# A bias store on another queue, a new order of transposes, row pieces of the query weights, and the last combines one by one

## The edit

The store of the bias row goes from the sync queue, after step 9 of the shared stage, to ScalarE's queue after step 27. In a step that passes two token tiles, the h transpose is issued after the first. One folded piece is stored every second step instead of in each, and the wait that guards its memory moves from weight chunk 20 to 26. The query weights come in four row pieces instead of four column pieces (the key weights in two), and TensorE transposes them row by row. The products of the first stage use other banks in another order, and the last three tiles of attention are combined one by one.

```diff
-            bank_of = list(range(2 * KC)) + [4, 6, 7, 0, 1, 2, 3, 4]
+            bank_of = list(range(2 * KC)) + [4, 0, 1, 2, 6, 7, 4, 3]
+            rows_before = (0, 1, 2, 3, 0, 0, 0, 4)
...
-                for n in range(KC):
-                    cols = slice(n * P, (n + 1) * P)
-                    sp.dma_start(w_qkv[:, :, cols], q_rows[:, :, cols]).then_inc(q_loaded[n], 16)
+                for k in range(KC):
+                    sp.dma_start(w_qkv[:, k, 0:D], qkv[k * P:(k + 1) * P, 0:D]).then_inc(q_loaded[k], 16)
...
-                elif i == 2 * KC:
-                    sp.wait_ge(bias_made, 2)
-                    sp.dma_start(bias_row.rearrange("(c p) -> p c", p=P), bias_v[:, :],
-                                 allow_slow_non_contiguous=True).then_inc(bias_stored, 16)
+
+            def store_bias(act):
+                act.wait_ge(bias_made, 2)
+                act.dma_start(bias_row.rearrange("(c p) -> p c", p=P), bias_v[:, :],
+                              allow_slow_non_contiguous=True).then_inc(bias_stored, 16)
...
+                def turn_row(m, k):
+                    pe.wait_ge(q_loaded[k] if m == 0 else k_loaded[k // 2], 16)
+                    for n in range(KC):
+                        part = pe.transpose(banks[m * KC + n][:, k * P:(k + 1) * P],
                                             w_qkv[:, k, m * D + n * P:m * D + (n + 1) * P], ident)
+                        if k == KC - 1:
+                            part.then_inc(group_done, 1)
...
+                    def pass_x(t):
+                        if t > 1:
+                            turn_x(t)
+                            store_x16(sp, t)
+                        if t + 2 < NT:
+                            load_x(t + 2)
...
-                        for t in routed_in(s):
-                            if t > 1:
-                                turn_x(t)
-                                store_x16(sp, t)
-                            if t + 2 < NT:
-                                load_x(t + 2)
+                        for t in routed_in(s)[:1]:
+                            pass_x(t)
...
                         if s > 0:
                             turn_h(2 * s - 1)
+                        for t in routed_in(s)[1:]:
+                            pass_x(t)
...
-                        if s > 0:
-                            store_fold(sp, s - 1)
+                        if s % 2 == 1:
+                            store_fold(sp, s // 2)
...
+                        if s == LATE + 1:
+                            store_bias(act)
...
-                    combine_first(NT - 3)
-                    combine_first(NT - 2)
-                    combine(NT - 3)
-                    combine_first(NT - 1)
-                    combine(NT - 2)
-                    combine(NT - 1)
+                    for t in range(NT - 3, NT):
+                        combine_first(t)
+                        combine(t)
```

More of the change, by code:

```diff
@@ L349, in fold_programs @@
             groups = (turns + [("split_v", 2, k) for k in range(KC)] + products[:1]
-                      + [("split_o", 0, k) for k in range(KC)] + products[1:])
-            bank_of = list(range(2 * KC)) + [4, 6, 7, 0, 1, 2, 3, 4]
+                      + [("split_o", 0, k) for k in range(KC)] + products[1:5] + products[7:] + products[5:7])
+            bank_of = list(range(2 * KC)) + [4, 0, 1, 2, 6, 7, 4, 3]
+            rows_before = (0, 1, 2, 3, 0, 0, 0, 4)
             def made(kind, m, n):
@@ L376, in sync @@
                 q_rows = qkv.rearrange("(c p) n -> p c n", p=P)
-                for n in range(KC):
-                    cols = slice(n * P, (n + 1) * P)
-                    sp.dma_start(w_qkv[:, :, cols], q_rows[:, :, cols]).then_inc(q_loaded[n], 16)
+                for k in range(KC):
+                    sp.dma_start(w_qkv[:, k, 0:D], qkv[k * P:(k + 1) * P, 0:D]).then_inc(q_loaded[k], 16)
                 for i in range(2):
-                    cols = slice(D + i * D // 2, D + (i + 1) * D // 2)
-                    sp.dma_start(w_qkv[:, :, cols], q_rows[:, :, cols]).then_inc(k_loaded[i], 16)
+                    rows = slice(i * KC // 2, (i + 1) * KC // 2)
+                    sp.dma_start(w_qkv[:, rows, D:2 * D], q_rows[:, rows, D:2 * D]).then_inc(k_loaded[i], 16)
                 sp.dma_start(xb[0], X_FLAT[0:P, :]).then_inc(x_loaded[0], 16)
@@ L452, in tensor @@
             def tensor(pe):
[L453 to L456, removed]
+                def turn_row(m, k):
+                    pe.wait_ge(q_loaded[k] if m == 0 else k_loaded[k // 2], 16)
+                    for n in range(KC):
+                        part = pe.transpose(banks[m * KC + n][:, k * P:(k + 1) * P],
                                             w_qkv[:, k, m * D + n * P:m * D + (n + 1) * P], ident)
-                    last.then_inc(group_done, 1)
+                        if k == KC - 1:
+                            part.then_inc(group_done, 1)
                 def turn_small():
@@ L473, in product @@
                         pe.wait_ge(v_moved[n // 2], 32)
-                    if KC - 1 <= q < 2 * KC - 1:
-                        pe.wait_ge(ab_done, q - KC + 2)
-                    if q == 2 * KC - 1:
+                    wait(pe, ab_done, rows_before[q])
+                    if q == 6:
                         pe.wait_ge(lo_done, made("product", 0, 0))
@@ L518, in tensor @@
                 for m in range(2):
-                    for n in range(KC):
-                        turn(m, n)
+                    for k in range(KC):
+                        turn_row(m, k)
                 for n in range(KC):
@@ L532, in banks_free @@
             def banks_free(pe, b):
-                pe.wait_ge(lo_done, made("product", 1, 0) if b == 0 else made("product", 1, 2))
+                pe.wait_ge(lo_done, (made("product", 0, 2), made("product", 1, 3), made("product", 1, 2))[b])
             def scalar(act):
@@ L580, in scalar @@
                 keep_x_high(1)
+                split_hi(act, 2)
+                split_hi(act, 3)
+                high("product", 1, 3)
                 high("product", 1, 1)
                 high("product", 1, 2)
-                split_hi(act, 2)
-                high("product", 1, 3)
-                split_hi(act, 3)
             def vector(dve):
@@ L637, in vector @@
                         low("turn", m, n)
+                beta_row(0)
                 stats(dve, 0)
+                beta_row(1)
                 for k in range(KC):
@@ L641, in vector @@
                 split_small()
-                beta_row(0)
+                beta_row(2)
                 normalise(dve, 0)
-                beta_row(1)
                 low("product", 0, 0)
@@ L647, in vector @@
                     low("split_o", 0, k)
-                beta_row(2)
+                beta_row(3)
                 low("product", 0, 1)
-                beta_row(3)
                 low("product", 0, 2)
@@ L653, in vector @@
                 low("product", 0, 3)
+                split_ab()
                 low("product", 1, 0)
-                split_ab()
                 split_lo(dve, 0)
@@ L658, in vector @@
                 split_lo(dve, 1)
+                split_lo(dve, 2)
+                split_lo(dve, 3)
+                low("product", 1, 3)
                 low("product", 1, 1)
                 low("product", 1, 2)
-                split_lo(dve, 2)
-                low("product", 1, 3)
-                split_lo(dve, 3)
                 keep_bias()
-            return sync, store_piece, gpsimd, tensor, banks_free, scalar, vector
+            return sync, store_piece, store_bias, gpsimd, tensor, banks_free, scalar, vector
         def gate_up(pe, xt, weights, g_bank, u_bank, g_width=H, u_at=H):
@@ L738, in expert_stages @@
         def expert_stages(fold):
-            fold_sync, store_fold, fold_gpsimd, fold_tensor, fold_banks_free, fold_scalar, fold_vector = fold
+            fold_sync, store_fold, store_bias, fold_gpsimd, fold_tensor, fold_banks_free, fold_scalar, fold_vector = fold
             assert NT == KC * E and KC == 4 and HC == 3 and NS == 2
@@ L1293, in _ @@
                                 if s == 1:
+                                    fold_banks_free(pe, 2)
                                     pe.wait_ge(shared_lo, IN_SPLITS + 2 * (b + 1))
@@ L1365, in in_high @@
                     def in_high(i):
-                        if i == 20:
+                        if i == 26:
                             act.wait_ge(fold_stored, 2 * KC * 16)
```

## What the kernel has to compute

```python
xn = layernorm(x)                                   # x: 4 x 1024 x 512
x_norm = layernorm(xn) * gamma + beta
q, k, v = x_norm @ Wq, x_norm @ Wk, x_norm @ Wv     # 512 x 512 each
s = softmax(causal(q @ k.T / sqrt(512))) @ v @ o_proj + xn
g = silu(mixture(xn))        # 8 experts, best 2 of each token, and a shared expert of 2 x 352
out = x + s * g
```

## Where the time went without the edit

| what | value |
|---|---|
| time, median of 3 runs (lowest to highest) | 1178.71 us (1176.1 to 1180.24) |
| the profiled execution: its time, its span | 1181.12 us, 1179.4 us |
| TensorE matmuls (PE) busy | 1145.7 us, 97% |
| VectorE (DVE), ScalarE (ACT), GpSimd (POOL) busy | 566.9, 471.0, 422.5 us |
| DMA, mean over the span | 178 GB/s |

### One profiled run, no edit

The page is one execution under the profiler, slowest core; times in us unless marked ns, Lnnn a source line. Parts: engine busy times, 40 slices in busy tenths (PEclk is TensorE's granted clock), DMA queues, the critical chain, the costliest instruction groups (busy, mean ns, idle before and its releaser), DMA issues. The chain is left out here.

```text
span 1179.4 us, 21143 instructions
## 1 busy us (share of the span) xinstructions
PE 1145.7 (97%) x6608; PEld 630.4 (53%) x6609; DVE 566.9 (48%) x1168; ACT 471.0 (40%) x824; POOL 422.5 (36%) x659
## 2 busy tenths in 40 slices
PE   8999979999999999999999999999999999999996
PEld 5555545555555555555555555554454454454442
DVE  6866656576648521121221221221377477477475
ACT  5543423444423222232232232233655645645652
POOL 2262323332200122222222222221764764754753
PEclk8999989999999999999999999999999999999998
DMA  9888987899733589988899787786766776665363
GB/s 283 219 203 223 253 164 198 191 223 240 191 78 80 102 155 201 204 200 203 204 206 190 176 177 177 182 176 172 139 161 192 159 166 185 161 165 165 116 157 93
DMA packets 371458, 210.22 MB, mean 178 GB/s; under 512 B 308912, under 2 KB 322232, under 8 KB 371392
## 3 DMA queue, kind: packets, MB, share of 16 engines
q1 hardware_dynamic: 360560, 173.68, 63.9%
q0 software_dynamic: 10800, 35.69, 11.9%
q10 hardware_dynamic: 32, 0.02, 0.0%
HBM read 89.31 MB, written 46.01 MB: 115 GB/s over the span
## 5 line engine op out<-in xcount | busy, mean ns | idle before, releaser
L676 PE MATMUL pair<-arena 128*128 (+2 forms) x3240 | 507.1, 313 | 2.6 <-DMA arena<-arena 1.4
L676 PEld LDWEIGHTS pair<-arena 128*128 128x128 f16 x3240 | 316.4, 98 | 186.0 <-issue 3.9
L683 PE MATMUL bank<-arena 128*128 (+1 forms) x1215 | 287.4, 382 | 12.8 <-DMA arena<-arena 12.8
L683 PEld LDWEIGHTS bank<-arena 128*128 128x128 f16 x1215 | 119.1, 98 | 142.2 <-DMA arena<-arena 12.2
L1522 DVE SCALAR_TENSOR_TENSOR arena<-pair,slot_unit,arena 128x352 f32<-128x352 f32 x71 | 41.4, 584 | 270.8 <-ACT arena L1438 244.9
L1438 ACT ACTIVATE arena<-pair,slot_unit 128x352 f32<-128x352 f32 x71 | 39.3, 554 | 207.3 <-PE pair L676 180.1
L1201 POOL COPY arena<-token_of 128x1 uint32 (+1 forms) x71 | 13.0, 183 | 279.0 <-issue 97.8
L1810 PE MATMUL bank<-arena 128*128 128x512 f16 x432 | 100.0, 384 | 2.3 <-DVE arena L1966 2.3
L1797 PE MATMUL pair<-arena 128*128 128x512 f16 (+3 forms) x576 | 97.5, 326 | 0.6 <-ACT arena L1854 0.6
L1203 POOL DMA_INDIRECT arena<-xn_rows,arena x71 | 71.0, 1000 | 55.6 <-POOL arena L1201 52.5
L1782 PE MATMUL bank<-arena 128*128 128x512 f16 x384 | 86.0, 379 | 1.6 <-PEq L1025 1.6
(11 more groups left out here) (186 smaller groups left out, 1178.6 us busy)
## 6 DMA issues: line engine op xcount, KB each, us to landing
slot_rows<-arena SPq DMA_DIRECT2D x71, 256.0 KB
arena<-in_L_attn_x_dram SPq DMA_DIRECT2D x64, 256.0 KB, 3.5
xn_rows<-arena SPq DMA_DIRECT2D x32, 260.0 KB, 2.8
shared_rows<-arena SPq DMA_DIRECT2D x32, 256.0 KB
arena<-shared_rows SPq DMA_DIRECT2D x32, 256.0 KB
out_dram<-arena SPq DMA_DIRECT2D x32, 256.0 KB, 2.1
arena<-in_L_ffn_wg_dram SPq DMA_DIRECT2D x32, 176.0 KB, 3.1
arena<-in_L_ffn_wu_dram SPq DMA_DIRECT2D x32, 176.0 KB, 3.3
```

The lines of the kernel that those rows point to most:

```text
L676: last = pe.matmul(bank[:, 0:width], xt[:, a, c, :], weights(c, b, col, width), start=(c == 0 and i == 0), stop=(c == KC - 1 and i == 2))
L683: last = pe.matmul(bank[:, :], ht[:, a, c, :], weights(c, b), start=(start and c == 0 and i == 0), stop=(stop and c == HC - 1 and i == 2))
```

## A guess before measuring

TensorE was taken to bound the kernel, busy 1145.7 of 1179.4 us. Savings of 8.5 + 3.8 + 0.7 = 13 us gave 1166, plus 1 us for new waits: 1167 us, range 1162 to 1175.

## Timing with the edit

About level: a run takes 0.27% less time than it did.

| what | before | after |
|---|---|---|
| time, median of 9 runs (lowest to highest) | 1178.31 us (1176.1 to 1180.24) | 1174.99 us (1173.44 to 1176.76) |
| ratio after to before, 95% interval | | 0.9973 (0.9963 to 0.9983) |
| the profiled execution: its time, its span | 1181.12 us, 1179.4 us | 1174.52 us, 1172.8 us |
| TensorE matmuls busy | 1145.7 us | 1140.6 us |

The kernel became faster by 3.3 us (1178.31 - 1174.99), a quarter of the 13 us that were summed up. The two profiled executions lie 6.6 us apart, because that of before was 2.8 us above its median. So the traces are read here for the place of a loss, and the timed runs for its size.

The account below looks back on a forecast made before the run.

Parts of the forecast that it names:

- 8.5 us for the bias row's store: Early store on the sync queue delays the h transpose: 6.56 us of TensorE idle plus 1.90 us of slow matmuls saved.
- 3.8 us for the two-tile steps: h transpose issued before the second token tile, some 2.4 us sooner, gives back 2.4 + 1.4 us.
- 0.7 us for the end: TensorE waits 2.29 us for a combine behind the next tile's 0.67 us bias addition; combining one by one saves 0.7 us.
- nothing counted for the new first stage: Row pieces load query weights sooner, but all four groups finish with the last piece and splitting runs serially: counted as nothing.
- nothing for the order of banks: The changed bank order was counted as nothing.
- stands ahead of no transpose in its own queue: Claim that the bias row's store, issued late from ScalarE's queue, has no transpose behind it there; part of the 8.5 us.
- its way to a slower time: Scattered store delays other queues' transposes and late query groups hold up first products: about 1181 us, chance of slower 0.04.
- the stores of the folded matrices, counted as nothing: The changed stores of the folded matrices were expected to bring no gain or loss.

## Looking back

### Why the prediction was wrong

The forecast was 1167 us, from 8.5 us for the bias row's store, 3.8 us for the two-tile steps and 0.7 us for the end, with nothing counted for the new first stage. Measured were 1174.99 us: faster, as forecast, but by 3.3 us instead of 11.7 (1167 from the 1178.71 us known then).

- **Nothing for the first stage: this is the step that failed, and the main cause.** The prediction saw that all four query groups are done only with the last row piece, yet counted "nothing for it", and nothing for the order of banks. With the whole first stage put back and the rest of the change kept, the kernel took 1166.27 us, 12.2 us below before and 8.7 us below the changed kernel. So the rest of the change is worth about what was forecast for it, and the new first stage takes most of it back. Of the 8.7 us, 4.6 are lost without the bias row's store: with that store made harmless and the new first stage kept, the kernel took 1170.84 us. The other 4.2 us are a wait behind that store (the next point), which comes up with the new first stage alone. Two things are seen in the traces. In the new order VectorE's first beta product stands ahead of the splits of the value weights and waits 2.12 us for the output weights, so the splits start at 19.18 instead of 15.60 us and TensorE, busy without a gap before, waits 1.44 us for that beta product. The row pieces make the splits of the query weights come all at once at the end, and TensorE's first product waits 0.96 us for them. Either half alone left the kernel 6.1 to 6.7 us below before instead of 12.2. The rows to see it in were there: the timeline of VectorE, with the splits at 15.5 us and the beta product at 18.3 us, and the output weights' landing at 17.6 us (issued at 7.81, 9.8 us to land).
- **The store late, from ScalarE's queue, "stands ahead of no transpose in its own queue": true, and no protection.** Written in its late place as four rows of 512 bytes of other data, instead of 512 words of 4 bytes, it made the kernel 4.2 us faster (1170.84 against 1174.99 us). Of the sync queue's transposes, the one right behind the scattered store took 12.9 us to land and the next 6.9 us; with four rows the latter took 3.0 us. The Trainium skill, "DMA: Bandwidth & Descriptors", section "Issuing engines are not separate DMA queues", says that transfers run on the same 16 DMA engines whichever engine starts them, and interleave. The trace agrees: a transpose issued by the sync queue 0.4 us behind the store fed TensorE 12.9 us after its issue (356.23 to 369.16 us). The prediction named this, together with query groups done late, as its way to a slower time, and gave that a chance of 0.04; both came, with 4.2 and 4.6 us where it had put 8.5 and 6. With the old first stage the same store caused no gap, its transpose landing after 8.7 us, so these 4.2 us are contained in the first stage's 8.7 us and are not to be added to them. Why the transpose takes longer behind the new first stage stays open.
- **8.5 us for the store in its old place: right.** With the store written as four rows of other data there, the kernel before took 1169.59 us, 8.8 us less.
- **3.8 us for the two-tile steps: too large by what moved on.** The step near 94 us lost 4.25 us before (2.88 idle, 1.37 in slow matmuls); with the new order of transposes alone in the kernel before, the next step lost 1.60 us, which leaves 2.65. That kernel gained 5.2 us in all, since its order also shortens the wait behind the store.
- **0.7 us at the end: about right.** The wait fell from 2.29 to 1.82 us. The last product's 4.69 instead of 6.38 us are not shown to be the change's: a kernel with the old end had 4.69 us too, behind the full 2.29 us.

The sum of the three gains, 13 us, compares with 12.2 us measured when the first stage stays old; the stores of the folded matrices, counted as nothing, are among these 12.2 us and were not timed alone. The range, 1162 to 1175 us, allowed 8 us on the side of a loss, and the uncounted first stage used all of it: 1174.99 us lies at its edge.

### What to carry to other kernels

A part of a change that "only reorders" needs its own sum: for each engine that it touches, ask what the first instruction in the new order waits for, and when that arrives. An instruction that waits for the last of several loads belongs behind the work that is ready. Moving a store to another queue takes it out of the way of the instructions behind it, but did not keep it from the transposes of the first queue here, which still landed after 12.9 and 6.9 us. The store in single words cost 8.8 us in its early place and, with the new first stage, 4.2 us in its late one; four rows cost neither. They were rows of other data; what gathering the bias into rows first would cost was not timed.

### What the runs showed of the hardware

- A store of 2 KB in 512 words of 4 bytes took 10.2 us to land from the sync queue before the change and 10.0 us from ScalarE's behind it (8.9 to 9.8 us in the other four kernels that have it), and for 8 us behind the early one the core's DMA moved 23 and 19 GB/s, against 248 and 292 GB/s with four rows of 512 bytes. The Trainium skill, "DMA: Bandwidth & Descriptors", section "Specifications", names 512 bytes as the least size for full rate, with read-modify-write below it. The trace agrees with the slow landing; that the core's other traffic fell with it is more than a slow transfer, and how a store of 2 KB does so no run here shows.
- Two kernels with the same instructions can differ by chance in the first steps: the kernel before and the one with the early store in four rows issue the same instructions up to that store, at about 150 us, yet the latter started its shared stage at 36.69 instead of 37.67 us. Differences of a microsecond or two in one pair of traces are no evidence.
- Idle time does not always make the matmuls behind it slow: nine took 4.02 us after 6.56 us idle and 3.24 us after 2.99, but 2.12 us after 3.51. In the first case TensorE worked at a granted clock of 1.00 (the level of 2.4 GHz) until the gap began at 163.1 us; the clock was 0.61 from 165 to 167 us and 0.50 (1.2 GHz) from 167 to 173 us. In the second it was still 1.00 from 367 to 369 us and 0.50 from 371 to 373 us, so it fell when the matmuls had begun. In the third it stayed at 1.00 from 160 to 168 us.
